# Own rows of x, bias and W1 loaded after the first gathered tile, in a two-layer graph kernel

### What does this kernel compute?

```python
# x (4096, 256), adj (4096, 4096) of 0 and 1
h = relu(layernorm(x))
x = x + (adj @ (h @ W0)) + b0                  # 8 heads of 32 columns side by side
h = relu(layernorm(x))
A = adj + eye; d = rsqrt(A.sum(axis=1))        # normalised adjacency
x = x + relu(((A * d[:, None] * d[None, :]) @ h) @ W1)
```

### Which lines change?

The sync engine waits for the rows of gathered tile 0 before it issues x of the own rows, bias and W1. x is loaded in two parts (four own tiles, and the 32 static rows alone). W and W1 are laid out on the host so that each partition reads one piece of 2 KB instead of two of 1 KB. On TensorE, W product 3 moves behind the first four parts of tile 0's products and W product 4 behind tile 1's transposes. On VectorE, the copy of tile 0's transposes comes ahead of `add_product(0)`, and tile 1's cast ahead of `add_product(1)`. On GpSimd, the addition of bias to own tile 0 moves from behind `gather(1)` to behind `gather(2)`.

```diff
@@ sync engine @@
             load_half(HALVES - 1)
-            sp.dma_start(w[:, 0], w0_in.rearrange("(q p) e -> p q e", p=P)).then_inc(w_loaded, 16)
-            sp.dma_start(x1[:, 0:HEAD, :], x_head_in.rearrange("p (a d) -> p a d", d=D)).then_inc(x_head_loaded, 16)
+            sp.dma_start(w[:, 0], w0_in.rearrange("p (q e) -> p q e", q=2)).then_inc(w_loaded, 16)
+            sp.wait_ge(*rows_loaded(0))
+            sp.dma_start(x1[:, 0:OWN_TILES, :], x_head_in[:, 0:OWN_TILES * D].rearrange("p (a d) -> p a d", d=D)).then_inc(x_head_loaded, 16)
+            sp.dma_start(x1[0:STATIC, OWN_TILES, :], x_head_in[0:STATIC, OWN_TILES * D:HEAD * D]).then_inc(x_head_loaded, 16)
             sp.dma_start(bias[:], b_in.partition_broadcast(P)).then_inc(bias_loaded, 16)
-            sp.dma_start(w[:, 1], w1_in.rearrange("(q p) e -> p q e", p=P)).then_inc(w1_loaded, 16)
+            sp.dma_start(w[:, 1], w1_in.rearrange("p (q e) -> p q e", q=2)).then_inc(w1_loaded, 16)
@@ TensorE @@
             transpose_rows(0)
-            w_product(3)
             for part in range(0, 4):
                 sel_products(0, part)
-            w_product(4)
+            w_product(3)
             sel_products(0, 4)
             sel_products(0, 5)
             transpose_rows(1)
+            w_product(4)
             sel_products(0, 6)
@@ VectorE @@
             pad_static()
+            copy_transposed(0)
             add_product(0)
-            copy_transposed(0)
+            row_ones(1)
             add_product(1)
-            row_ones(1)
             add_product(2)
@@ GpSimd @@
-                pool.wait_ge(x_head_loaded, 16)
+                pool.wait_ge(x_head_loaded, 32)
...
             gather(1)
-            add_bias_head(0)
             digits(1)
             gather(2)
-            for i in range(1, 4):
+            for i in range(0, 4):
                 add_bias_head(i)
             gather(3)
@@ host @@
-        "w0_in": np.ascontiguousarray(w0.transpose(1, 0, 2)).reshape(D, D),
-        "w1_in": np.ascontiguousarray(w1),
+        "w0_in": np.ascontiguousarray(w0.transpose(1, 0, 2).reshape(2, P, D).transpose(1, 0, 2)).reshape(P, 2 * D),
+        "w1_in": np.ascontiguousarray(w1.reshape(2, P, D).transpose(1, 0, 2)).reshape(P, 2 * D),
```

### What did one profiled run look like?

The page is one execution under the profiler, slowest core; times in us unless marked ns, Lnnn a source line. Parts: engine busy times, 40 slices in busy tenths (PEclk is TensorE's granted clock), DMA queues, the critical chain, the costliest instruction groups (busy, mean ns, idle before and its releaser), DMA issues.

```text
span 142.6 us, 2627 instructions; the slowest of 8 cores (139.2 to 142.6 us)
## 1 busy us (share of the span) xinstructions
PE 124.7 (87%) x978; PEld 102.1 (72%) x978; DVE 89.9 (63%) x231; ACT 88.8 (62%) x147; POOL 30.1 (21%) x54
## 2 busy tenths in 40 slices
PE   7900569999999999799999999999999999999760
PEld 7900247888888888687879898989788888654540
DVE  0364997869999983675809859453186624668340
ACT  3067599599199921483997723399893980652240
POOL 8500010001003044308076133000100057140000
PEclk9985556999999999959999999999999999999999
DMA  4999999999999999992999999996000000000021
GB/s 79 271 275 304 319 312 351 336 341 307 355 340 280 190 325 327 328 329 88 339 337 262 295 349 329 300 311 286 5 0 0 0 5 0 0 0 0 7 96 65
DMA packets 4449, 30.11 MB, mean 211 GB/s; under 512 B 464, under 2 KB 1360, under 8 KB 2640
## 3 DMA queue, kind: packets, MB, share of 16 engines
q1 hardware_dynamic: 3568, 14.94, 34.4%
q0 software_dynamic: 864, 14.94, 31.6%
HBM read 29.36 MB, written 0.52 MB: 210 GB/s over the span
## 4 chain that ended last, share of the span: by engine, by line
PE 54%; DMA 28%; ACT 5%; DVE 5%; SPq 3%; issue 2%; POOL 1%
PE bank L385 30%; DMA bias<-b_in 20%; PE bank L415 8%; DMA stage<-bundles_in 8%; PE bank L444 7%; PE bank L368 4%; ACT spare L614 3%; PE bank L459 3%; SPq L278 2%; ACT zero_out L624 1%; DVE h1split L895 1%; PE bank L351 1%; PE bank L397 1%; DVE arena L845 1%; DVE bn L828 1%
## 5 line engine op out<-in xcount | busy, mean ns | idle before, releaser
L385 PE MATMUL bank<-hsplit,arena 128*128 128x257 f16 (+1 forms) x384 | 45.4, 273 | 0.0
L385 PEld LDWEIGHTS bank<-hsplit,arena 128*128 128x128 fp8e5 x384 | 37.3, 98 | 6.3 <-issue 0.8
L330 PE MATMUL bank<-arena,hsplit 128*128 128x272 fp8e5 x256 | 31.8, 286 | 0.0
L624 ACT ACTIVATE zero_out<-stage 128x2176 fp8e5<-128x2176 f32 (+1 forms) x12 | 30.5, 2543 | 1.2 <-DMA stage<-bundles_in 1.0
L330 PEld LDWEIGHTS bank<-arena,hsplit 128*128 128x128 f16 x256 | 25.8, 101 | 5.3
L845 DVE TENSOR_SCALAR arena<-stage 128x2176 fp8e5<-128x2176 f32 (+1 forms) x12 | 19.7, 1644 | 3.5 <-DMA stage<-bundles_in 2.8
L315 PE MATMUL bank<-arena,edge_ones 128*128 128x272 fp8e5 x64 | 10.0, 316 | 10.0 <-DVE arena L845 10.0
L315 PEld LDWEIGHTS bank<-arena,edge_ones 128*128 128x128 f16 x64 | 6.7, 108 | 12.4 <-issue 7.1
L1307 POOL TENSOR_TENSOR h1split<-h,h1split 128x256 f16<-128x256 f32 (+1 forms) x9 | 6.9, 768 | 35.3 <-ACT h1split L692 35.1
L919 DVE COPY arena<-bank 128x512 f32<-128x512 f32 x6 | 4.2, 692 | 11.7 <-PE bank L368 11.7
L614 ACT ACTIVATE arena<-arena,shift,inv 128x256 f32<-128x256 f32 x16 | 8.3, 588 | 2.8 <-DVE shift L821 2.8
(11 more groups left out here) (127 smaller groups left out, 171.2 us busy)
## 6 DMA issues: line engine op xcount, KB each, us to landing
stage<-bundles_in SPq DMA_DIRECT2D x8, 1088.0 KB, 22.8
spare<-x_in SPq DMA_DIRECT2D x4, 512.0 KB, 9.2
arena<-x_in SPq DMA_DIRECT2D x4, 512.0 KB, 26.0
x<-x_head_in SPq DMA_DIRECT2D x1, 640.0 KB, 25.1
w<-w_in SPq DMA_DIRECT2D x2, 256.0 KB, 30.9
out<-x SPq DMA_DIRECT2D x1, 256.0 KB, 2.5
out<-x SPq DMA_DIRECT2D x2, 128.0 KB, 1.9
bias<-b_in SPq DMA_DIRECT2D x1, 128.0 KB, 28.6
```

The costliest lines, as they stand in the source:

```text
L330: last = nc.tensor.matmul(head_banks[q][half][:, 0:HALF_COLS], hsplit[:, b, at:at + P], col8[:, b, half * HALF_COLS:(half + 1) * HALF_COLS ...
L385: last = nc.tensor.matmul(sums_out, sel8[:, j % 3, b // 4, :, b % 4], h, start=b == 0 and i == 0, stop=b == BLOCKS - 1 and i == 1)
L624: nc.scalar.activation(zero_out[:, 0:values.shape[1]], values, ACT.Exp, scale=ZERO_SCALE, accum_out=count, saturate=False).then_inc(zeros_ ...
```

### How fast was the old version?

| | before |
|---|---|
| time, median of 3 runs | 143.86 us (143.85 to 145.74) |
| the profiled execution | 144.35 us, span 142.6 us on the slowest core |
| spans of the 8 cores | 139.2 to 142.6 us |
| TensorE matmuls busy | 124.7 us (87%) |
| VectorE busy | 89.9 us (63%) |
| ScalarE busy | 88.8 us (62%) |
| GpSimd busy | 30.1 us (21%) |
| moved by DMA | 30.11 MB, 14.94 MB of it by the indirect gathers |
| granted TensorE clock, mean | 0.94 |

### Did it help?

Slower: a run takes 2.7% more time than it did.

The changed kernel takes 148.51 us (median; 147.72 to 150.03), the kernel before 144.19 us in the same comparison. The ratio is 1.027, with a 95% interval of 1.023 to 1.032: slower, by about 3.9 us. The medians lie 4.3 us apart; the ratio leaves out those runs of both kernels in which part of the chip ran in a slower state. The prediction said 148.0 us, slower.

A forecast was written before the change was run, and what follows sets the result against it. From 61.3 us TensorE was taken to bound the kernel. The sum was 143.9 + 4.3 + 1, less 1.2 for bias catching up: 148.0 us, 8 times in 10 between 141.6 and 151.0.

The forecast's parts named there:

- TensorE bounds the stretch and nothing later takes a delay back: From 61.3 us TensorE's chain has hardly a gap; what moves tile 0's first products moves the end, without later slack.
- Bias lands too late and W product 3 waits: Bias, now following x behind gathers 1 and 2, lands near 73 us; TensorE idles from near 68 to near 74.5 us.
- About 0.75 us for each small piece, because each waits for one long gathered row, so bias lands near 73 us: On the DMA queue: 8 + 2 + 8 pieces per engine, issued near 59 us, at 0.75 us each, land near 73 us.
- W product 3 may run near 74.5 us and TensorE gets there near 68: After bias, 0.7 us on GpSimd and 0.4 on VectorE precede W product 3, near 74.5 us; TensorE idles from near 68.
- a gap between the gathers that lets bias catch up: Between the gathers bias catches up some of its delay, say 1.2 us, taken off the forecast sum.
- 1 us for the clock: On TensorE, about 1 us more is lost to a lowered clock after the idling.
- A gain of 2.2 us: Node list about 1 us earlier, tile 0's products near 64.5 instead of 67.4 us, W product 3 moved: about 2.2 us gained.
- VectorE holds tile 1's cast behind the same wait: VectorE, working in order, holds tile 1's cast behind the wait for bias that delays W product 3; no separate size given.
- The rival, that the new orders cost the time: From the experiments, without a chance: new orders of the uses are the loss; with early loads, time stays 147 us or more.

### Why was the prediction right, and which of its steps failed?

The main cause of the result: x of the own rows and bias, issued only once tile 0's rows had landed, were held on the DMA engines by the second gather. On the slowest core bias landed at 70.2 us, 12.2 us after its issue; TensorE stood idle for 4.05 us ahead of W product 3 and then ran at half clock for about 5 us (granted clock 0.52). With only the sync engine's wait taken out the kernel took 143.25 us against 143.32 for the kernel before, a ratio of 1.000 (0.997 to 1.003), where the whole change has 1.027 (1.023 to 1.032). All the rest of the change together moves the time by nothing that could be measured.

- *TensorE bounds the stretch and nothing later takes a delay back.* Right. From the first product behind W product 4 to the first output activation TensorE's chain took 62.9 us (78.72 to 141.61) on the slowest core, before it 62.8 us (74.90 to 137.68).
- *Bias lands too late and W product 3 waits.* Right, and the cause of the result. With the second gather held back until bias was in, bias landed 3.4 to 5.0 us after its issue instead of 10.9 to 13.2.
- *About 0.75 us for each small piece, because each waits for one long gathered row, so bias lands near 73 us.* This step failed, in its rule and its number. Bias landed at 70.2 us. Of the late loads five pieces moved in 4.5 us beside 68 gathered rows, and in the next 4.6 us 224 moved beside 47; on every core bias landed 1.0 to 4.4 us after the second gather's last row. With x in twice as many pieces bias took 12.6 instead of 12.2 us. The loads are complete only once the gather's queued rows have run out; how many pieces they have hardly matters. The prediction had read the 6.5 us between the landings of x and of bias in the kernel before as a price per piece. That was one core: on six of the eight cores of the same profile the two landings lie 2.5 to 3.4 us apart, with the same number of pieces.
- *W product 3 may run near 74.5 us and TensorE gets there near 68.* The first was 71.5 and the second 67.5 us, so the wait was 4.05 us, where the prediction had 6.5, less 1.2 for a gap between the gathers that lets bias catch up. There was such a gap: between 66.6 and 70.2 us the gathers took 35% of the engines, the other loads 67%.
- *1 us for the clock.* Too small. On the slowest core the stretch from tile 0's first product to the first product behind W product 4 took 14.92 us. Without the sync engine's wait it took 8.16; 4.05 of the difference is the wait, and 2.7 are left, with the granted clock at 0.52 for 5.3 us; on the five cores that waited 2.9 us or more it is 1.7 to 3.2. With TensorE kept busy by 60 added matmuls in the wait the clock stayed at 1.00, and W product 3, 3.81 us late, cost 3.9 us. In the Trainium skill, "Trainium Architecture — The Big Picture", section "The five engines, in one table", TensorE runs at 1.2 GHz cold and at 2.4 GHz after sustained work. The trace agrees: 0.52 behind the wait, 1.00 from 76.8 us.
- *A gain of 2.2 us: the node list no longer waits for bias, tile 0's rows come earlier, W product 3 moves back.* This step failed: no such gain shows. With the loads issued early and all the rest of the change in place the ratio was 1.000. The prediction read the gain from the slowest core of one profile, the only one of eight whose node list waited for bias (2.25 us); on the other seven bias had landed before GpSimd asked. On that slowest core tile 0's first product began at 67.42 us, but the median of the eight cores is 64.58; after the change the median is 63.63, and W product 3, which no longer stands ahead of it, takes 1.03 of that difference. Tile 0's rows did land earlier, at 57.1 instead of 61.6 us on the two slowest cores, but TensorE came to its transposes only at 61.8 us. Before the change four of the eight cores had waited 0.17 to 0.52 us for that tile's cast, so next to nothing was bought.
- *VectorE holds tile 1's cast behind the same wait.* It did, until 71.38 us, but TensorE reached the transposes of tile 1 only at 76.7 us, when the cast was done. It cost nothing of its own.

So the total came within 0.5 us partly by luck. Wait and clock cost the slowest core 4.05 + 2.7 = 6.8 us; the prediction had 6.5 + 1 - 1.2 = 6.3, a clock term too small by 1.7 us against a wait too long by 1.3. The 2.2 us that it took off as a gain of the change stand for something else. The time is that of the slowest core, and in the kernel before that core was late already, by 2.8 us at tile 0's first product, through a wait that its neighbours did not have and what followed from it. So 6.8 us on one core became 4.2 us from the slowest core of the one profile to that of the other (142.6 to 146.8 us). The rival, that the new orders cost the time, is refuted: with the old orders put back and the loads late the kernel took 152.3 us, with 7.86 us of waiting.

What stays open in part is why the late loads fare so differently from core to core (W product 3 waited 0.4 to 4.05 us). The rows of tile 0 landed between 53 and 57 us on them; core 1 had them early and still waited 3.14 us. One thing that tells the cores apart is whether x was issued before the second gather's rows began to move. In the changed kernel it was issued at most 1.0 us ahead of the first of them (on the two cores with the shortest waits) and up to 1.3 us behind; on core 1 it was 0.4 us behind. In this kernel and in its variants that issue x late and in one load, that with the gather held back aside, x was in 3.3 to 4.8 us after its issue on the five cores that issued it 2.7 us or more ahead of that first row, and took 8.1 to 11.2 us on those that issued it at most 1.0 us ahead or later, as far as the traces have the landing. Bias, issued behind x, took 5.0 to 14.9 us even on those five: on one of them half of its pieces had moved by 56.0 us, ahead of the first row at 57.4, and the last came at 61.4. Why some pieces pass beside the rows and others wait is not shown.

### What carries over to other kernels?

Putting a small load behind a gather to let the gather land earlier trades a time that may have slack for one that may not: ask what the consumer of each would have done meanwhile. A small load issued beside a large gather can be held until the gather's queued rows are through, here for 9 to 13 us instead of 3 to 5, so what is needed soon must be issued before the gather; moving 128 KB of bias ahead took the ratio from 1.027 to 1.005. And before a gain is booked from the slowest core's chain, look whether the other cores have that wait at all.

### What did the runs show of the hardware?

On the slowest core the queue of the loads was all but shut out while a gather had rows queued: 5 pieces against 68 rows in 4.5 us, then 224 against 47. This was not a fair alternation of single pieces.

A TensorE wait of 2.9 to 4.05 us (cores 0, 1, 2, 5 and 7) was followed by W product 3 in 1.96 to 2.08 us; after waits of 0.4 to 1.57 us (cores 3, 4 and 6) it took 1.13 us, at full clock. The length of the wait alone does not settle it: with the old orders of TensorE and VectorE put back one core waited 3.11 us, and its W product 3 took 1.13 us and the 32 products behind it 3.73, as at full clock.

GpSimd's additions of bias, 0.72 us each in the kernel before, took 5.01 us for four when they fell together with VectorE's cast of a tile (2.46 us instead of 2.29). Some 2.1 us were lost, about one cast. The kernel before shows both cases: its next three additions took 2.09 to 2.10 us on the four cores on which the cast began only behind them, and 4.17 and 4.15 us on cores 1 and 3, where it fell into their middle. On core 5 it began during the last of them; there the additions took 2.09 us and the cast 2.84. The Trainium skill, "SBUF — State Buffer", section "SBUF: two separate sides", says that VectorE, in a mode that uses two ports or with two inputs from SBUF, and GpSimd share one pair of ports under an exclusive lock that is held for a whole instruction, so that the other one blocks. These numbers agree; which of its modes the cast runs in is shown by no run here.
